# Graph-attention neighbour sums turned and broadcast by TensorE in float32, read by ScalarE, and the routing of batch 2 moved around the last graph norm

## The chip, the cores and the metric

One core of a Trainium2 chip runs the whole program. Its engines are TensorE (PE, matrix products), VectorE (DVE), ScalarE (ACT), GpSimd (POOL) and SyncE (SP, which here only issues DMAs). Each takes its own instructions in order and waits on semaphores for the others. The metric is the device time in microseconds (us).

## The reference

A decoder layer over 4 batches of 256 tokens with 256 features, in float32:

```
x = layernorm(x + attention(x))             # 32 query heads, 8 key heads, causal, rope
x = layernorm(x + graph(ctx, adjacency=x))  # two graph-attention layers
x = layernorm(x + experts(x))               # 8 experts, the 2 best of each token
# one graph-attention layer, 8 heads of 32:
feat = einsum('nf,hfo->hno', h, W)
attn_self, attn_neigh = feat . a_self, feat . a_neigh      # one number per head and node
e = leaky_relu(attn_self[:, :, None] + attn_neigh[:, None, :], 0.2) + MASK_VAL * (1 - adj)
out = elu(softmax(e) @ feat + b)
```

The adjacency of the graph layers is the output of the attention block, and the experts are chosen from the output of the second norm.

## The kernel before

**Stages.** Attention of batches 0 and 1 comes first. Then a loop of 73 steps (`steps()`, written out once for each engine, with the same counter `k`) works through 64 units of graph attention. There are eight layers in the order of `LAYERS` (`li` 0 to 7; two layers for each batch), and a layer has 8 units: head pair `hp` times row tile `it`. `r` is `k % 8`. Attention of batches 2 and 3 and the splitting of the expert weights are placed into the same steps by tables (`S_STEP`, `T_STEP`, `V_STEP`, `W1_STEP`, `W2_STEP`, `X2_STEP`). After step 72 comes the routing of the last batch, then `tables()`, then 23 expert tiles, then the last norm.

**One unit.** PE's `spread_n(j)` broadcasts, for two units (j = unit / 2), the neighbour sums of two heads to all 128 partitions: two products with `delta` (a selector) as weights and `nT` (the turned neighbour sums) as the moving operand, into one of two banks `EB`. ACT's `fifth(j)` takes 0.2 times that bank. DVE's `mask_max(n)` makes the leaky relu and adds the mask. ACT's `gexp(n)` takes the exponential, POOL's `scale_p(n)` divides by the row sum, PE's `turn_p(n)` transposes, ACT's `pt_copy(n)` copies out, and PE's `agg` multiplies four units by the features. The exponentials sit in a ring of 5 buffers (`RING`).

**Once a layer.** At r = 5 of the layer before, PE's `self_neigh(li)` computes the self and neighbour sums (nodes on partitions, 16 columns). At r = 6 DVE's `sn_parts` scales the self sums and splits the neighbour sums into three bf16 parts; at the end of r = 6 PE's `turn_n` transposes these, and at r = 7 DVE's `n_turned` copies them to `nT` (24 rows: 3 parts of 8 heads). At the end of r = 7 PE runs `spread_n(4 * nxt)`, the first of the new layer; the second stands at the start of step r = 0. ACT's `fifth` of the new layer stands at the end of r = 7, ahead of `gexp` of the old layer's last unit.

**Two shared banks.** Small PE results go by turns into the banks `PB`; `bank_uses()` lists the uses, and a use waits until the one two places earlier has been read.

**Routing.** For batch b: PE `turn_x2`, ACT `copy_x2`, PE `logits`, DVE `route_logits`, ACT `route_exp`, DVE `route_choose`, PE `ranks`, DVE `route_slots`; then POOL `scatter` writes the rows to their places in memory (4 indirect DMAs for each batch). `tables()` turns the counts of all batches into the table `tab`, which the experts wait for. `pad` then writes 8 padding rows, four from SP, four from ACT; the first tile is loaded when all scatters and pads have landed.

**Order at the end.** `logits(2)` stands in step 66, ahead of `agg(7, 1)` of step 67. `route_choose(2)` stands in step 67, ahead of `elu_in(7, 1)` of step 68, and `route_slots(2)` ahead of the last `graph_norm(3)` in step 72. POOL clears `sel` and `brow` after its last scatter; ACT waits for that before it copies the bias rows, takes the high halves of two experts' second weights (`high_w2`) and issues its pads.

Of the kernel before, what the change touches and what calls it, by code (L numbers as in the profile page):

```python
# [14 lines left out]
P = 128  # L15
B, S, D = 4, 256, 256
N = B * S
T = N // P
# [79 lines left out]
def decoder_layer(nc, t, out):  # L98
    with ExitStack() as ctx:
# [88 lines left out]
        braw = carve([16, D])  # L188

# [20 lines left out]
        delta = sb("delta", [P, GH, P], BF16)  # L210
# [18 lines left out]
        nparts = sb("nparts", [P, 2, 3, GH], BF16)  # L229
        nrest = sb("nrest", [P, 2, GH])  # L230
        nT = sb("nT", [P, 2, S], BF16)
# [31 lines left out]
        tiles_e = sb("tiles_e", [P, E])  # L263
        base_e = sb("base_e", [P, E])
        end_e = sb("end_e", [P, E])
        tcl = sb("tcl", [P, TILES])
        te = sb("te", [P, TILES])
        tb = sb("tb", [P, TILES])
        trow = sb("trow", [P, TILES])
        last = sb("last", [P, 1])  # L270
        tab = sb("tab", [P, 2 * TILES + E], I32)
        padf = sb("padf", [P, E])
        zero = sb("zero", [P, ROW])
        selc = sb("selc", [16, E + 1])
        b1T = sb("b1T", [P, E * 8])
# [34 lines left out]
        sn_full, sn_read, nT_full, nT_read = (sem(n) for n in ("sn_full", "sn_read", "nT_full", "nT_read"))  # L310
        nparts_ready = sem("nparts_ready")
# [42 lines left out]

        def s_bank(b, k):
# [7 lines left out]
        def pb_wait(pe, *key):  # L363
# [7 lines left out]
            elif kind == "nT":  # L371
                pe.wait_ge(nT_read, at + 1)
# [31 lines left out]
        def _(sp):  # L404
# [18 lines left out]
            sp.dma_start(b1T[:, :], t["b1T"]).then_inc(rt_in, 16)  # L423
# [78 lines left out]
            sp.dma_start(braw, t["b2"]).then_inc(braw_in, 16)  # L502
            for e in range(E - 2, E):
# [51 lines left out]
        def _(pool):  # L555
# [19 lines left out]
            nc.gpsimd.tensor_copy(delta[0:24, :, :], bc(delta8[:, :], 2, P)).then_inc(consts_ready, 1)  # L575
# [3 lines left out]
            nc.gpsimd.memset(zero[:, :], 0.0).then_inc(ids_ready, 1)  # L579
            pool.wait_ge(ids_ready, 2)  # L580
            nc.gpsimd.tensor_copy(zero[:, D:D + 1], ids[:, T:T + 1]).then_inc(zero_ready, 1)
            nc.gpsimd.tensor_copy(x2e[:, :, D:D + 1], ids[:, 0:T].unsqueeze(2)).then_inc(ids_ready, 1)
            pool.wait_ge(ids_ready, 3)
# [40 lines left out]
            for n in range(UNITS):  # L624
# [11 lines left out]
                if 57 <= n < 61:  # L636
                    scatter(1, (n - 57) // 2, (n - 57) % 2)
            inverse_root(norm_x2(3), 2, 2)
            for b in range(2, B):
# [3 lines left out]
            pool.wait_ge(rt_in, 80)  # L643
# [26 lines left out]
            pool.wait_ge(x2_ready, B)  # L670
            nc.gpsimd.memset(sel[:, :, :], 0.0).then_inc(sel_clear, 1)
            nc.gpsimd.memset(brow[:, :], 0.0).then_inc(sel_clear, 1)
# [15 lines left out]
        def _(act):  # L688
# [79 lines left out]
            def steps():  # L768
                for k in range(STEPS):
# [28 lines left out]
                    if k - 4 in X2_STEP and k < UNITS or k == 67:  # L798
                        route_exp(X2_STEP[k - 4] if k < UNITS else 2)

# [10 lines left out]
            def copy_x2(b):  # L811
                act.wait_ge(x2_turned, b + 1)
                nc.scalar.activation(x2T[:, :, :], ps[:, OB, :].rearrange("p (a d) -> p a d", a=2), ACT.Copy
# [8 lines left out]
            for g in range(HKV):  # L822
                exps(0, g)
                if g == 5:
                    copy_feat(0)
# [7 lines left out]
            act.wait_ge(braw_in, 16)  # L833
# [31 lines left out]
        def _(dve):  # L865
# [125 lines left out]
            def sn_parts(li):  # L991

                dve.wait_ge(sn_full, li + 1)
                sn = ps[:, pb_bank("sn", li), 0:32].rearrange("p (t s h) -> p t s h", t=2, s=2)
                wait(dve, masked, 8 * (li - 1))
                wait(dve, nT_full, li)
                nc.vector.tensor_scalar(sself[:, li % 2], sn[:, :, 0, :], -0.8, None, ALU.mult)
                link(nc.vector.tensor_copy(nparts[:, :, 0, :], sn[:, :, 1, :]))
                nc.vector.tensor_tensor(nrest[:, :, :], sn[:, :, 1, :], nparts[:, :, 0, :], ALU.subtract).then_inc(sn_read, 1)
                dve.wait_ge(sn_read, li + 1)  # L1000
                link(nc.vector.tensor_copy(nparts[:, :, 1, :], nrest[:, :, :]))
                nc.vector.tensor_tensor(nparts[:, :, 2, :], nrest[:, :, :], nparts[:, :, 1, :], ALU.subtract
                                        ).then_inc(nparts_ready, 1)

            def n_turned(li):
                dve.wait_ge(nT_full, li + 1)
                wait(dve, nb_full, 4 * (li - 1))
                if li == 0:
                    dve.wait_ge(consts_ready, 9)
# [691 lines left out]
```

## Time and profile before

| what | us |
|---|---|
| median of 3 runs | 631.04 |
| lowest and highest of them | 627.12, 631.25 |
| the profiled execution | 628.02 |
| span of the profiled execution | 626.1 |
| busy: PE, DVE, ACT, POOL | 432.8, 417.3, 300.6, 262.1 |

Busy times are of one execution, whose span leaves out 1.9 us of its own time. An engine that is busy for two thirds of the span can still set the end of one stage and wait in another, so the shares must be read stage by stage.

### The profile page before, as it was taken

The numbers are of one execution on the slowest core, as the hardware profiler recorded it, in microseconds if no ns is written. First come the engines' busy times: TensorE is split into PE (matmuls) and PEld (weight loads), VectorE is DVE, ScalarE is ACT, GpSimd is POOL, SyncE is SP. The second block draws the span as 40 slices with busy tenths as digits, with TensorE's granted clock in tenths as the row PEclk, the third lists the DMA queues.
The fourth block names the chain that finished last, engine by engine and source line by source line (L and its number), as shares of the span: only waits on it lengthen the run. The fifth ranks groups of instructions, "written<-read, shape, count | busy, mean of one in ns | idle before, by whom it ended". The sixth has DMA issues, their size and how long they took to land.

```text
span 626.1 us, 12529 instructions
## 1 busy us (share of the span) xinstructions
PE 432.8 (69%) x4017; PEld 287.0 (46%) x4018; DVE 417.3 (67%) x1116; ACT 300.6 (48%) x752; POOL 262.1 (42%) x324
## 2 busy tenths in 40 slices
PE   5745877596677886659965665444119999999930
PEld 3512344244444554435543443222117887788820
DVE  4949546547689678998478997935544565565527
ACT  1310531275166993548838585631127556665610
POOL 6000000147266685647669799991400221222112
PEclk9958799599766998879976756555559999999985
DMA  8331200062002323000009100000654666566433
GB/s 235 93 87 35 64 2 1 31 179 67 28 1 71 125 82 131 2 2 1 3 7 343 56 17 18 17 17 1 203 213 175 248 235 228 222 243 243 168 96 132
DMA packets 34681, 64.52 MB, mean 103 GB/s; under 512 B 4788, under 2 KB 27140, under 8 KB 31300
## 3 DMA queue, kind: packets, MB, share of 16 engines
q1 hardware_dynamic: 31384, 57.70, 27.9%
q0 software_dynamic: 1872, 5.13, 2.3%
q10 hardware_dynamic: 1380, 1.12, 0.6%
q8 instruction: 24, 0.39, 0.3%
q14 instruction: 21, 0.17, 0.1%
HBM read 30.49 MB, written 9.20 MB: 63 GB/s over the span
## 4 chain that ended last, share of the span: by engine, by line
PE 40%; DVE 23%; POOL 11%; ACT 8%; issue 7%; DMA 7%; SPq 2%; ACTq 1%; POOLq 0%; DVEq 0%
PE ps L1606 9%; DVE w L931 6%; POOL work L621 6%; PE ps L1381 5%; PE ps L1619 5%; ACT w L721 3%; POOL x_rows L610 3%; PE ps L1621 3%; DVE work L1018 2%; PE ps L1399 2%; POOL grv L618 2%; ACT work L737 2%; PE ps L1455 2%; DVE work L1025 2%; DMA KS<-k_parts 2%
## 5 line engine op out<-in xcount | busy, mean ns | idle before, releaser
L621 POOL TENSOR_SCALAR work<-work,grv 128x256 f32<-128x256 f32 x128 | 142.6, 1124 | 6.3
L931 DVE TENSOR_REDUCE w<-ps 128x2 f32<-128x512 f32 (+1 forms) x96 | 63.1, 686 | 39.9 <-PE ps L1315 35.5
L618 POOL TENSOR_TENSOR grv<-psums,mone 128x2 f32<-128x2 f32 x64 | 48.6, 760 | 72.0 <-ACT work L737 71.6
L1455 PE MATMUL ps<-ident,work 128*128 128x128 f32 x256 | 54.9, 354 | 30.0 <-POOL work L621 25.7
L849 ACT ACTIVATE work<-ps,b1T 128x128 f32<-128x128 f32 x184 | 52.1, 365 | 44.4 <-PE ps L1606 43.7
L721 ACT ACTIVATE w<-ps 128x512 f32<-128x512 f32 x96 | 54.2, 604 | 37.1 <-PE ps L1354 25.3
L746 ACT ACTIVATE work<-ps 128x512 f32<-128x512 f32 x64 | 38.4, 600 | 62.6 <-PE ps L1455 62.6
L1018 DVE SCALAR_TENSOR_TENSOR work<-ps,sself,work 128x256 f32<-128x256 f32 x128 | 55.6, 475 | 19.2 <-ACT work L731 18.9
L737 ACT ACTIVATE work<-work,mx 128x256 f32<-128x256 f32 x128 | 63.9, 507 | 9.3 <-DVE mx L1025 9.0
L1217 DVE TENSOR_TENSOR work<-work 128x512 f16<-128x512 f32 x46 | 31.8, 692 | 45.7 <-ACT work L854 45.7
L1619 PE MATMUL ps<-w,work 128*128 x184 | 61.1, 379 | 0.2 <-DVE work L1217 0.2
L1455 PEld LDWEIGHTS ps<-ident,work 128*128 128x128 f32 x256 | 39.6, 183 | 42.0 <-POOL work L621 34.2
L590 POOL TENSOR_SCALAR vare<-mv 128x2 f32<-128x2 f32 x12 | 3.0, 252 | 127.2 <-DVE mv L955 127.2
L1025 DVE CUSTOM_DVE_ANT_0 work<-work 128x256 f32<-128x256 f32 x128 | 51.9, 442 | 2.2
L650 POOL CAST work<-selc 16x128 f16 x23 | 6.4, 279 | 107.1 <-DVE dest L1212 90.3
L1621 PE MATMUL ps<-w,work 128*128 x184 | 50.2, 273 | 0.0
L1381 PE MATMUL ps<-w 128*32 128x128 f32 (+1 forms) x1024 | 47.9, 330 | 3.2 <-ACT w L721 1.7
L1381 PEld LDWEIGHTS ps<-w 128*32 128x32 f32 x1024 | 29.7, 110 | 23.9 <-ACT w L721 7.1
L1606 PE MATMUL ps<-work,KS 128*128 128x128 f16 x576 | 35.8, 225 | 1.4 <-DMA KS<-w 1.4
L1320 PE MATMUL ps<-ident_b,maskS 128*128 128x256 bf16 x64 | 19.4, 303 | 23.6 <-DVE w L931 22.8
L1606 PEld LDWEIGHTS ps<-work,KS 128*128 128x128 f16 x576 | 34.8, 101 | 1.9 <-DMA KS<-w 1.7
L1606 PE MATMUL ps<-work 128*128 128x128 f16 x528 | 31.3, 219 | 0.0
(195 smaller groups left out, 902.5 us busy)
## 6 DMA issues: line engine op xcount, KB each, us to landing
w<-in_w SPq DMA_DIRECT2D x14, 1024.0 KB, 6.9
KS<-w SPq DMA_DIRECT2D x12, 1024.0 KB
work<-w SPq DMA_DIRECT2D x11, 1024.0 KB, 4.6
work<-x_rows SPq DMA_DIRECT2D x23, 129.0 KB, 2.0
work<-in_w SPq DMA_DIRECT2D x2, 1024.0 KB, 8.2
w<-y_rows SPq DMA_DIRECT2D x8, 256.0 KB, 4.3
q_parts<-w SPq DMA_DIRECT2D x8, 192.0 KB, 2.8
w<-q_parts SPq DMA_DIRECT2D x8, 192.0 KB
```

Source lines behind the costliest of these rows:

```text
L618: nc.gpsimd.tensor_tensor(grv[:, n % 2, :], psums[:, n % RING, :], mone[:, :], ALU.pow).then_inc(recip_ready, 1)
L621: ins = nc.gpsimd.tensor_scalar(es[:, n % RING, i, :], es[:, n % RING, i, :], grv[:, n % 2, i:i + 1], None, ALU.mult)
L721: nc.scalar.activation(PT[:, g % 2, u, :], ps[:, SB[k % 2], :], ACT.Exp, scale=SCALE).then_inc(t_free, 1)
L737: ins = nc.scalar.activation(es[:, n % RING, i, :], es[:, n % RING, i, :], ACT.Exp, scale=-1.0, bias=mx[:, n % RING, i:i + 1], accum_out=p ...
L931: nc.vector.tensor_reduce(o, ps[:, s_bank(b, k), :].rearrange("p (h j) -> p h j", h=w), AX.X, ALU.max, negate=True).then_inc(s_free, 1)
L1018: ins = nc.vector.scalar_tensor_tensor(out=es[:, n % RING, i, :], in0=ps[:, EB[n // 2 % 2], S * i:S * i + S], scalar=sself[:, li % 2, it, ...
L1025: ins = nc.vector.tensor_tensor_reduce(out=es[:, n % RING, i, :], in0=es[:, n % RING, i, :], in1=Mt[:, b % 2, it, :], scale=1.0, scalar=3. ...
L1381: ins = nc.tensor.matmul(ps[32 * i:32 * i + 32, OB, S * part + P * kt:S * part + S], w, pt, start=(c == 0 and kt == 0 and part == 0), stop ...
L1455: ins = nc.tensor.transpose(ps[:, pb_bank("p", n), c0:c0 + 128], es[:, n % RING, i, 128 * jt:128 * jt + 128], ident[:, :])
L1606: ins = nc.tensor.matmul(ps[:, 2 + 2 * par + half, P * f:P * f + P], w[:, k, ws, c0:c0 + P], xp[:, par, k, xs, :], start=(k == 0 and xs == ...
L1619: nc.tensor.matmul(ps[:, 6 + par, :], gp[:, par, 0, k, :], w[:, at:at + 2 * D], start=(k == 0), stop=(k == 7), skip_group_check=True)
L1621: nc.tensor.matmul(ps[:, 6 + par, 0:D], gp[:, par, 1, k, :], w[:, at:at + D], start=False, stop=False, skip_group_check=True)
```

## The change

`self_neigh` no longer makes the neighbour sums with nodes on partitions: it makes them already turned (8 rows, one for each head, 256 columns), with the attention vectors as weights and the node features as the moving operand, beside the self sums (now 8 columns for each row tile). ACT's `copy_sn` reads both at r = 6. `sn_parts`, `turn_n`, `n_turned` and their bank use go. `delta` and `nT` are float32, so the products of `spread_n` are float32 ones. The tables of the routing and `zero` now lie in `delta`'s memory, and `b1T` in a work area, so `zero` is filled after the last `spread_n`, and `b1T` is loaded late. POOL's clears of `sel` and `brow` stand before its last scatters. `logits(2)` stands in step 67 behind `agg(7, 1)`, `route_logits(2)` in step 69, and `route_choose(2)`, `ranks(2)` and `route_slots(2)` behind the last graph norm, between the pieces of the routing of batch 3, which gets a bank of its own.

```
-    uses = [("mt", 0), ("sn", 0), ("feat", 0), ("nT", 0), ("mt", 1)]
+    uses = [("mt", 0), ("sn", 0), ("feat", 0), ("mt", 1)]
...
-        if k % 8 == 6 and nxt < len(LAYERS):
-            uses.append(("nT", nxt))
...
-        delta = sb("delta", [P, GH, P], BF16)
+        delta = sb("delta", [P, GH, P])
...
-        nT = sb("nT", [P, 2, S], BF16)
+        nT = sb("nT", [P, 2, S])
...
+        def route_bank(b):
+
+            return (OB, SB[0])[b % 2]
...
             sp.wait_ge(x2_ready, B)
             sp.dma_start(braw, t["b2"]).then_inc(braw_in, 16)
+            sp.dma_start(b1T, t["b1T"]).then_inc(braw_in, 16)
...
+            pool.wait_ge(nb_full, 4 * len(LAYERS))
+            nc.gpsimd.memset(zero[:, :], 0.0).then_inc(ids_ready, 1)
...
             inverse_root(norm_x2(3), 2, 2)
+            pool.wait_ge(x2_ready, B)
+            nc.gpsimd.memset(sel[:, :, :], 0.0).then_inc(sel_clear, 1)
+            nc.gpsimd.memset(brow[:, :], 0.0).then_inc(sel_clear, 1)
             for b in range(2, B):
...
+                    if r == 6 and li + 1 < len(LAYERS):
+                        copy_sn(li + 1)
...
+            def copy_sn(li):
+                act.wait_ge(sn_full, li + 1)
...
+                bank = pb_bank("sn", li)
+                nc.scalar.activation(sself[:, li % 2], ps[:, bank, 0:2 * GH].rearrange("p (t h) -> p t h", t=2), ACT.Copy, scale=-0.8)
+                nc.scalar.activation(nT[0:GH, li % 2, :], ps[0:GH, bank, S:2 * S], ACT.Copy).then_inc(sn_read, 1)
...
-                    if r == 6 and li + 1 < len(LAYERS):
-                        sn_parts(li + 1)
-                    if r == 7 and li + 1 < len(LAYERS):
-                        n_turned(li + 1)
+                    if k == 69:
+                        route_logits(2)
...
                     if r == 0 and li >= 2 and LAYERS[li - 2][1] == 1:
-                        if k == STEPS - 1:
-                            route_slots(2)
                         graph_norm(LAYERS[li - 2][0])
...
-                    if k == 66:
-                        route_logits(2)
-                    if k == 67:
-                        route_choose(2)
...
             steps()
+            route_choose(B - 2)
             route_logits(B - 1)
+            route_slots(B - 2)
             route_choose(B - 1)
             route_slots(B - 1)
             tables()
...
+                for k in range(kt):
+                    rows = ctxT[:, S * b:S * b + S] if L == 0 else h1T[:, k, :]
+                    nc.tensor.matmul(ps[0:GH, bank, S:2 * S], wa(k)[:, GH:2 * GH], rows, start=(k == 0), stop=(k == kt - 1))
                 for it in range(2):
                     for k in range(kt):
-                        ins = nc.tensor.matmul(ps[:, pb_bank("sn", li), 16 * it:16 * it + 16], src(k, it), wa(k),
+                        ins = nc.tensor.matmul(ps[:, bank, GH * it:GH * it + GH], src(k, it), wa(k)[:, 0:GH],
                                                start=(k == 0), stop=(k == kt - 1))
...
-                    if r == 6 and nxt < len(LAYERS):
-                        turn_n(nxt)
...
-                    if k == 66:
+                    if k == 67:
                         logits(2)
-                    if k == 68:
-                        ranks(2)
...
             turn_x2(B - 1)
             logits(B - 1)
+            ranks(B - 2)
             ranks(B - 1)
```

PE around the start of layer 6 (steps 45 to 48), before: L1416 is `self_neigh(6)`, L1455 `turn_p`, L1434 `turn_n`, L1466 `agg`, L1445 `spread_n`, L1546 the first product of `ranks(0)`.

```order
L1416 MATMUL ps<-wa,work 128x16 x4
L1455 MATMUL ps<-ident,work 128x128 x4
L1434 MATMUL ps<-ident_b,nparts 24x128 x2
L1455 MATMUL ps<-ident,work 128x128 x4
L1466 MATMUL ps<-work 32x256 x8
L1445 MATMUL ps<-nT,delta 128x256 x2
L1546 MATMUL ps<-chosen,before 128x8
```

The same place of PE now: L1394 and L1397 are `self_neigh(6)`, L1427 `turn_p`, L1438 `agg`, L1417 `spread_n`.

```order
L1394 MATMUL ps<-work,wa 8x256 x2
L1397 MATMUL ps<-wa,work 128x8 x4
L1427 MATMUL ps<-ident,work 128x128 x8
L1438 MATMUL ps<-work 32x256 x8
L1417 MATMUL ps<-nT,delta 128x256 x2
L1514 MATMUL ps<-chosen,before 128x8
```

The transpose of the parts is gone, two products of 256 columns stand ahead of the small ones, and the transposes of two units follow each other directly.

PE at the end of the steps, before: L1390 is `turn_x2`, L1538 `logits`, L1466 `agg(7, 1)`, L1546 to L1550 `ranks(2)`, L1478 the transpose of the last layer's output.

```order
L1390 MATMUL ps<-ident,x2e 128x128 x4
L1455 MATMUL ps<-ident,work 128x128 x4
L1538 MATMUL ps<-gw,KS 128x8 x4
L1466 MATMUL ps<-work 32x256 x8
L1546 MATMUL ps<-chosen,before 128x8
L1547 MATMUL ps<-chosen,before 128x8
L1548 MATMUL ps<-chosen,ones_b 128x8
L1549 MATMUL ps<-chosen,ones_b 128x8
L1550 MATMUL ps<-chosen,ones_b 128x8
L1478 MATMUL ps<-ident,work 128x128 x4
```

And now: L1366 is `turn_x2`, L1438 `agg(7, 1)`, L1506 `logits`, L1450 the transpose of the last layer's output, L1514 the first product of `ranks(2)`.

```order
L1366 MATMUL ps<-ident,x2e 128x128 x4
L1427 MATMUL ps<-ident,work 128x128 x4
L1438 MATMUL ps<-work 32x256 x8
L1506 MATMUL ps<-gw,KS 128x8 x4
L1450 MATMUL ps<-ident,work 128x128 x4
L1366 MATMUL ps<-ident,x2e 128x128 x4
L1506 MATMUL ps<-gw,KS 128x8 x4
L1514 MATMUL ps<-chosen,before 128x8
```

`logits(2)` moved behind `agg(7, 1)`, and `ranks(2)` behind `logits(3)`.

DVE between the choice for batch 2 and the last graph norm, before: L1122 ends `route_choose(2)`, L1033 and L1036 are `elu_in(7, 1)`, L1045 is `elu_out`, L982 to L955 the sum and statistics of `graph_out(3)`, L1127 starts `route_slots(2)`.

```order
L1122 TENSOR_TENSOR chosen<-oh 128x16
L1033 TENSOR_SCALAR work<-ps,bT 128x256
L1036 TENSOR_SCALAR work<-work 128x256
L1045 SCALAR_TENSOR_TENSOR work<-work 128x256
L982 TENSOR_TENSOR x2e<-ps,x 128x2x256
L951 BN_STATS stats<-x2e 128x6 x2
L955 BN_AGGR mv<-stats 128x2 x2
L1127 TENSOR_TENSOR pos<-ps,run 128x16
```

And now: L1019 and L1022 are `elu_in(7, 1)`, L1031 `elu_out`, L1075 to L1080 `route_logits(2)`, L989 `graph_out(3)`, L968 the last graph norm, L1084 starts `route_choose(2)`.

```order
L1019 TENSOR_SCALAR work<-ps,bT 128x256
L1022 TENSOR_SCALAR work<-work 128x256
L1031 SCALAR_TENSOR_TENSOR work<-work 128x256
L1075 TENSOR_TENSOR lg<-ps,gb 128x16
L1078 TENSOR_REDUCE lmax<-lg 128x2
L1079 TENSOR_TENSOR lg<-lg,lmax 128x16
L1080 COPY lmax<-lmax 128x2
L989 TENSOR_TENSOR x2e<-ps,x 128x2x256
L958 BN_STATS stats<-x2e 128x6 x2
L962 BN_AGGR mv<-stats 128x2 x2
L968 TENSOR_SCALAR x2e<-x2e,mv,rstd 128x256 x2
L1084 TENSOR_REDUCE lsum<-prob 128x2
```

The choice for batch 2 left the place ahead of the last elu and now follows the last graph norm.

## Rows read from the trace of the kernel before

**Rows 1.** The page: granted TensorE clock in 40 slices of the span, in tenths.

```profile
PEclk9958799599766998879976756555559999999985
```

**Rows 2.** Busy time by stretch: start:end, length, PE, PEld, DVE, ACT, POOL; clock, DMA.

```profile
200.00:240.00 40.00, 33.86 (x408) 19.82 (x407) 29.29 (x73) 34.64 (x76) 31.02 (x28) 0.97 0.34 122
400.00:423.00 23.00, 10.33 (x49) 6.66 (x49) 11.20 (x37) 8.58 (x25) 21.36 (x25) 0.50 0.06 23
```

**Rows 3.** Chain that ended last, PE products: start, us, what (xrecords).

```profile
111.78 3.78 PE ps L1399 x8
...
355.32 1.74 PE ps L1425 x8
```

**Rows 4.** The same chain: `spread_n` pairs on it.

```profile
133.69 0.22 PE ps L1445 x2
...
187.72 0.54 PE ps L1445 x2
...
203.62 0.34 PE ps L1445 x2
...
286.92 0.54 PE ps L1445 x4
...
354.15 0.39 PE ps L1445 x2
```

**Rows 5.** Timeline, PE and ACT: `spread_n(22)`, `turn_p` behind `sn_parts`, and small ACT reads.

```profile
332.13 0.59 PE L1445 MATMUL ps<-nT,delta 128*128 128x256 bf16 x2 [2.74 <-DVE work L1018]
...
280.66 1.09 PE L1455 MATMUL ps<-ident,work 128*128 128x128 f32 x4 [1.73 <-DVE nrest L999]
...
282.52 1.08 PE L1455 MATMUL ps<-ident,work 128*128 128x128 f32 x4 [0.40 <-ACT work L746]
...
276.43 0.36 ACT L726 ACTIVATE w<-ps 64x256 bf16<-64x256 bf16 x1
```

**Rows 6.** The chain: last piece of `sn_parts(1)`, and POOL taking over.

```profile
151.74 0.41 DVE nparts L1002
...
360.54 0.72 POOL grv L618
```

**Rows 7.** Timeline of the tail, all engines, 424 to 462 us.

```profile
424.09 0.60 ACT L746 ACTIVATE work<-ps 128x512 f32<-128x512 f32 x1 [2.02 <-PE ps L1455]
425.23 1.88 PE L1538 MATMUL ps<-gw,KS 128*128 128x8 f32 x8 [1.18 <-ACT KS L813]
427.04 1.94 PE L1466 MATMUL ps<-work 128*32 128x256 f32 x16
428.22 0.17 DVE L1107 TENSOR_REDUCE lsum<-prob 128x2 f32<-128x16 f32 x1 [0.28 <-ACT prob L818]
431.30 0.48 DVE L1033 TENSOR_SCALAR work<-ps,bT 128x256 f32<-128x256 f32 x1
...
437.25 0.74 DVE L961 TENSOR_SCALAR x2e<-x2e,mv,rstd 128x256 f32<-128x256 f32 x2
...
441.82 0.17 DVE L1098 TENSOR_TENSOR lg<-ps,gb 128x16 f32<-128x16 f32 x1 [3.84 <-PE ps L1538]
...
446.44 0.17 DVE L1127 TENSOR_TENSOR pos<-ps,run 128x16 f32<-128x16 f32 x1 [0.39 <-PE ps L1550]
...
447.57 0.17 DVE L1134 CAST slot<-slotf 128x4 int32<-128x4 f32 x1
...
452.32 0.46 DVE L1159 CAST tab<-padf 128x8 int32<-128x8 f32 x1
...
453.45 0.41 ACT L837 ACTIVATE work<-work 16x256 f16<-16x256 f32 x1 [10.28 <-POOL work L672]
453.83 3.72 SPq L398 DMA_DIRECT2D x_rows<-zero  x4
456.16 2.47 ACTq L398 DMA_DIRECT2D x_rows<-zero  x3
461.79 0.37 SPq L515 DMA_DIRECT2D work<-x_rows  x1
```

More of the change, by code:

```diff
@@ L188, in decoder_layer @@
         braw = carve([16, D])
+        b1T = carve([P, E * 8])
         W1f = w1[:, :, :, :].rearrange("p e k f -> p (e k f)").bitcast(F16)
@@ L262, in decoder_layer @@
         big, big2 = (work[:, TILES * E * i:TILES * E * (i + 1)].rearrange("p (a e) -> p a e", a=TILES) for i in range(2))
[L263 to L273, printed above, removed]
+        carve = carver(delta[:, :, :].rearrange("p h n -> p (h n)"))
+        tcl, te, tb, trow = (carve([P, TILES]) for _ in range(4))
+        last = carve([P, 1])
+        tiles_e, base_e, end_e = (carve([P, E]) for _ in range(3))
+        tab = carve([P, 2 * TILES + E], I32)
+        padf = carve([P, E])
+        zero = carve([P, ROW])
         selc = sb("selc", [16, E + 1])
-        b1T = sb("b1T", [P, E * 8])
         qd = nc.dram_tensor("q_parts", (B, 2, 3, 8, 16, S), BF16, kind="Internal").ap()
@@ L797, in steps @@
                         copy_x2(X2_STEP[k - 1])
-                    if k - 4 in X2_STEP and k < UNITS or k == 67:
+                    if k - 4 in X2_STEP and k < UNITS or k == 70:
                         route_exp(X2_STEP[k - 4] if k < UNITS else 2)
+            def copy_sn(li):
+                act.wait_ge(sn_full, li + 1)
+                if li == 0:
+                    act.wait_ge(consts_ready, 9)
+                wait(act, masked, 8 * (li - 1))
+                wait(act, nb_full, 4 * (li - 1))
+                bank = pb_bank("sn", li)
+                nc.scalar.activation(sself[:, li % 2], ps[:, bank, 0:2 * GH].rearrange("p (t h) -> p t h", t=2), ACT.Copy, scale=-0.8)
+                nc.scalar.activation(nT[0:GH, li % 2, :], ps[0:GH, bank, S:2 * S], ACT.Copy).then_inc(sn_read, 1)
             def copy_feat(li):
@@ L812, in copy_x2 @@
                 act.wait_ge(x2_turned, b + 1)
-                nc.scalar.activation(x2T[:, :, :], ps[:, OB, :].rearrange("p (a d) -> p a d", a=2), ACT.Copy
+                nc.scalar.activation(x2T[:, :, :], ps[:, route_bank(b), :].rearrange("p (a d) -> p a d", a=2), ACT.Copy
                                      ).then_inc(x2T_ready, 1)
@@ L824, in _ @@
                 if g == 5:
+                    copy_sn(0)
                     copy_feat(0)
@@ L989, in graph_norm @@
                 dve.wait_ge(x2_ready, b + 1)
[L991 to L1009, printed above, removed]
-                nc.vector.tensor_copy(nT[0:24, li % 2], ps[0:24, pb_bank("nT", li), 0:S // 2].bitcast(BF16)).then_inc(nT_read, 1)
             def mask_max(n):
@@ L1125, in route_slots @@
                 dve.wait_ge(rank_ready, b + 1)
-                link(nc.vector.tensor_tensor(pos[:, :, :], ps[:, OB, 0:2 * E].rearrange("p (t e) -> p t e", t=2),
+                link(nc.vector.tensor_tensor(pos[:, :, :], ps[:, route_bank(b), 0:2 * E].rearrange("p (t e) -> p t e", t=2),
                                              bc(run[:, :], 1, 2), ALU.add))
-                nc.vector.tensor_tensor(run[:, :], run[:, :], ps[:, OB, 2 * E:3 * E], ALU.add).then_inc(ranks_read, 1)
+                nc.vector.tensor_tensor(run[:, :], run[:, :], ps[:, route_bank(b), 2 * E:3 * E], ALU.add).then_inc(ranks_read, 1)
                 link(nc.vector.tensor_tensor(pos[:, :, :], pos[:, :, :], bc(stride_e, 1, 2), ALU.add))
@@ L1171, in _ @@
             normalise(0, 0)
-            sn_parts(0)
             for g in range(2, HKV):
                 maxima(1, g)
-                if g == 5:
-                    n_turned(0)
             maxima_parts(1)
@@ L1427, in features @@
                 ins.then_inc(feat_full, 1)
-            def turn_n(li):
-                pe.wait_ge(nparts_ready, li + 1)
-                pb_wait(pe, "nT", li)
-                dst = ps[0:24, pb_bank("nT", li), 0:S // 2].bitcast(BF16)
-                for it in range(2):
-                    ins = nc.tensor.transpose(dst[:, 128 * it:128 * it + 128], nparts[:, it].rearrange("p a h -> p (a h)"),
-                                              ident_b[:, :])
-                ins.then_inc(nT_full, 1)
             def spread_n(j):
                 li, hp = j // 4, j % 4
-                pe.wait_ge(nT_read, li + 1)
+                pe.wait_ge(sn_read, li + 1)
                 if j < 2:
@@ L1530, in turn_x2 @@
                 pe.wait_ge(x1_ready, B)
-                wait(pe, ranks_read, b)
-                turn(ps[:, OB, :], x2[:, 2 * b:2 * b + 2, :]).then_inc(x2_turned, 1)
+                wait(pe, ranks_read, b - 1)
+                turn(ps[:, route_bank(b), :], x2[:, 2 * b:2 * b + 2, :]).then_inc(x2_turned, 1)
             def logits(b):
@@ L1568, in _ @@
                     scores(1, g - 3)
-                if g == 7:
-                    turn_n(0)
             for g in range(6, HKV):
```

46 lines of the change are left out of this document (19 added, 27 removed).

## The prediction

> **What bounds the kernel now.** I first read the chain of work that ended last. It changes its engine with the stage, so the change has to be weighed stage by stage. Up to about 150 us PE's own queue is the path: a `spread_n` pair there stands on the chain between products [rows 4]. From there to 360 us the path passes between DVE, PE and ACT every few microseconds. In the stretch of 200 to 240 us both ACT and PE are nearly full, 34.6 and 33.9 us of 40 [rows 2]. From 360.54 us on [rows 6] POOL carries the path to the last unit: 21.4 us busy of 23 between 400 and 423, while PE is busy for 10.3 and has only half its clock [rows 2]. What PE, ACT or DVE gain or lose behind 360 us is covered by POOL until its last unit; what they lose ahead of it shifts everything. Behind 423 us comes a tail in which one short operation waits for the next [rows 7], then the expert tiles, whose code does not change and which I leave as they are.
>
> **The spread products.** A float32 product of 256 columns takes 1.74 / 4 = 0.435 us at the full 2.4 GHz (eight records are four products) and 3.78 / 4 = 0.945 us at half of it [rows 3]. A bf16 pair takes 0.22 us at full clock [rows 4], so about 0.44 at half. A pair in float32 therefore costs 0.65 us more at full clock and 1.45 at half. There are 32 pairs, 26 of them (j = 0 to 25) ahead of the point where POOL takes over. I followed the chain past each of the 26:
> - On the path with nothing beside them: j = 2 and 3 (as in the first row of that group), 8, the two that follow each other at 286.92 (16 and 17), 18, 19, and the two around 354.15 (24 and 25). Nine pairs at full clock: 9 x 0.65 = 5.85. The pair at 187.72 (j = 7) meets a clock that is just changing (0.54 us for a pair [rows 4]); I take +1.0.
> - Partly covered: j = 1 (PE has 0.5 us of waiting for ACT behind it), +0.3; j = 6 at half clock, 0.4 us of cover, +1.0; j = 22, the first of [rows 5], also at half clock, whose following `turn_p` holds up ACT's copy and with it `fifth`, +1.2. Together 2.5.
> - Covered, 13 pairs: they stand beside attention's norms or DVE's row maxima (j = 0, 4, 5, 12 to 15, 20, 21, 23) or in PE gaps of over a microsecond behind ACT's exponentials (9, 10, 11). If that cover is too thin each costs up to 0.65 or 1.45.
>
> Sum of the pairs: +9.35 us. Bounds: +5.85 if all that I call partly covered is hidden and j = 7 too, about +23 if none of the 26 is covered (18 x 0.65 + 8 x 1.45).
>
> **The sums, already turned.** `self_neigh` gains one product of 256 columns for a first layer and two for a second, 0.5 to 1.9 us of PE a time [rows 3]. At layer 0 it stands on the path, +0.5. At layer 2 it makes PE's transposes as late as DVE's `sn_parts` made them before, +0.2 net. At layer 6 it eats the gap that PE has ahead of the pair at 354.15. The others run beside DVE. Sum +0.7; bounds 0 and +3.
>
> **ACT's reads.** No row of before reads a [8, 256] float32 tile; a [64, 256] one takes 0.36 us, the last of [rows 5], and with the 16-column read I take 0.6 us a layer, between 0.3 and 0.8. Only layer 3's falls in the full stretch of ACT at 200 to 240 us [rows 2]; with one PE handover there that gets late, +0.95. `copy_sn` adds no wait of its own: everything of ACT's step behind it depends on PE work that stands behind `self_neigh` anyway. Queued behind it are `pt_copy` and attention's exponentials.
>
> **What goes away.** `sn_parts` costs DVE five operations and 0.9 to 1.3 us a layer, `n_turned` 0.3, `turn_n` 0.2 to 0.4 of PE. On the path: layer 1, where `sn_parts` is a link of the chain [rows 6] and the next one comes 0.75 us sooner, -0.75. Layer 4: `turn_p` waited 1.73 us, for DVE's read of the sums at the end, and the next `turn_p` (282.52) for a copy of the bank [rows 5]; ACT reads earlier and the bank's turn changes, -1.2. Layer 5: `sn_parts` ahead of `graph_out`, -0.8. Layer 0: -0.3. Sum -3.05; the rest stood beside PE or POOL. Bounds -1 and -5.
>
> **Up to 360 us:** 9.35 + 0.7 + 0.95 - 3.05 = +8.0 us.
>
> **The tail.** `agg(7, 1)` ran at 427.04 behind `logits(2)`, but its input was copied at 424.09 + 0.60 = 424.69 [rows 7]. Now it can start at 424.75 and end at 426.7. `elu_in` then starts at 426.8 in place of 431.30, since the choice for batch 2 (428.22 to 431.3) no longer stands ahead of it: 4.5 us earlier. `logits(2)`, 1.88 us, now fills PE from 426.7 to 428.6, and the transpose behind it is wanted at 428.6 too; `route_logits(2)` fits beside that transpose. So the last graph norm, ended at 437.99, ends at 433.5. The logits of batch 3 came 3.83 us behind it (441.82), in which DVE was idle; the choice for batch 2, 3.1 us, now fits in there. `route_slots(2)`, 1.3 us (446.44 to 447.74), was hidden behind POOL's root and now stands on the path, less 0.3 of ACT's exponential beside it: +1.0. With 0.1 for handovers, `tab` is ready 4.5 - 1.0 - 0.2 = 3.3 us sooner than 452.78. POOL's eight scatters of 1.26 us then run nearly back to back, from 439.6 to 449.7, just with the table. `zero`'s fill finds POOL idle ahead of the root; `b1T`'s load (0.4 us of SP's queue) shifts the weight loads behind it, which have over 5 us of slack.
>
> ACT waited 10.28 us for POOL's clears (453.45), so its two splits and pads came behind the table and its last pad stood later than SP's: ACT's three went out from 456.16 to 458.6, SP's four from 453.83 to 457.55 [rows 7]. With the clears early, ACT is done by then and SP's pads set the end: another -1.1. The first tile is loaded 4.4 us sooner than 461.79. Bounds -1 and -6.
>
> **Sum:** +8.0 - 4.4 = +3.6 us on the profiled execution's 628.02 gives 631.6. That execution lies 3.0 us under the median of 631.04, within the 4.1 us that the three runs span, so by the median it would be 634.6. I take the middle, 633. About 1% is what a measurement of this kernel can tell from no change.
>
> **The clock.** The digits fall to 5 to 7 in the slices after 156 and after 313 us, and stay at 5 from about 390 to 450 [rows 1]; PE is not full in these, 10.3 us of 23 in the one of [rows 2]. The longer products go into the first two of these places; none is left behind 400 us, so in the tail I expect no change. My sum leaves the clock as it is. The Trainium skill, "TensorE: Matmul & The Clock Gate", section "What's actually happening", says that the throttled clock is the default and that activity of the array releases it. By that rule, the trace agrees so far that the low digits go with a PE that waits; the same rule makes extra PE work partly pay for itself, which my sum does not count.
>
> **Rivals.**
> 1. *The clock rises.* If the float32 pairs keep PE's clock up where it fell between 156 and 350 us, two output projections of attention on the path shrink from 3.78 towards 1.74 us (-4), j = 6, 7 and 22 cost 0.65 at most (-2), and features and aggregates at half clock lose another 3 to 4. That is -10: 623. For it: the pairs are spread evenly through just those stretches. Against it: the falls come in gaps where PE waits over 2 us for DVE, which the change does not fill.
> 2. *The cover is too thin (slower).* The pair stands in PE's queue ahead of `turn_p`, and the ring of five buffers hands each delay on to DVE. If the 13 pairs that I call covered have under 0.65 us of slack, all 26 are on the path: 23 in place of 9.35, +14: 647. It decides where PE's gap behind a pair is shorter than the growth. Half of it gives 640.
> 3. *The tail gives nothing*, since the scatters or the weight loads set its end: -1 in place of -4.4: 636.5.
> 4. *The pairs are hidden* where I have them on the path, at half of their cost: 628.
>
> **Chances.** My forecast with its terms' bounds, 629 to 638: 0.48. Rival 1: 0.16. Rival 2, in full or in half: 0.18. Rival 3: 0.08. Rival 4: 0.10. Faster by over 1% (under 624.7) is nearly all of rival 1 and a little of 4: 0.18. Slower by over 1% (over 637.4) is rival 2 and the upper edge of the forecast and of 3: 0.24. Within 1%: 0.58. The range of 622 to 642 leaves out the far ends of 1 and 2.
>
> **What would show it.** In the profile after: `spread_n`'s chain pieces at 0.87 us a pair at full clock; DVE's first mask of a layer waiting for `fifth` longer than before; POOL reaching the state without gaps about 8 us later, near 368; from there to the last `scale_p` the same 62 us; `elu_in` 4.5 us sooner after the last `pt_copy`; `route_slots(2)` on the chain; ACT's two splits ahead of the table; and 32.7 us in place of 37.1 from the end of the last copy (424.69) to the load of the first tile (461.79). Wrong would make it: a clock at 9 in slices that show 5 to 7 now, or the state without gaps beginning over 12 us later.

## The result: faster by 0.7%, where a small loss was forecast

The changed kernel takes 625.59 us (median of 14 runs, 622.30 to 628.94), the kernel before on the same chip 630.32 (14 runs, 627.12 to 634.04): ratio 0.993, 95% interval 0.9909 to 0.9952. Two more sets of runs gave 626.15 (6 runs, ratio 0.9931) and 626.64 (12 runs, 0.9957). The forecast was 633, which is 3.6 us slower than before by its own sum; the medians show 4.7 us faster. The profiled execution has a span of 625.5 us.

The page of the profile after, its granted clock, against [rows 1]:

```profile
PEclk9959699799777999979977685765559999999985
```

To see which stage gained, I cut both traces at the same events: the first mask of unit 0, the first mask of unit 47, POOL's last reciprocal (unit 63), the load of the first expert tile, the end. Busy time by stretch, columns as in [rows 2], of the kernel before:

```profile
119.80:352.20 232.40, 175.67 (x1614) 107.17 (x1614) 175.69 (x479) 144.90 (x357) 143.65 (x158) 0.82 0.24 76
352.20:420.20 68.00, 35.35 (x204) 22.85 (x200) 54.48 (x172) 41.07 (x106) 60.22 (x60) 0.63 0.05 16
420.20:461.80 41.60, 11.53 (x62) 8.30 (x62) 21.84 (x88) 7.45 (x11) 12.56 (x18) 0.50 0.31 102
461.80:626.10 164.30, 131.86 (x1541) 106.44 (x1541) 89.54 (x247) 80.14 (x231) 32.43 (x52) 0.91 0.56 203
```

And after:

```profile
122.10:352.20 230.10, 185.35 (x1648) 116.28 (x1649) 169.40 (x446) 145.22 (x364) 141.84 (x156) 0.88 0.24 76
352.20:424.30 72.10, 42.30 (x238) 27.54 (x236) 53.51 (x165) 43.35 (x114) 64.30 (x62) 0.71 0.04 16
424.30:460.80 36.50, 11.35 (x62) 8.22 (x62) 21.49 (x88) 7.67 (x11) 16.67 (x20) 0.50 0.35 117
460.80:625.50 164.70, 132.21 (x1541) 106.75 (x1541) 89.58 (x247) 80.13 (x231) 32.43 (x52) 0.90 0.57 203
```

| stretch | forecast | measured |
|---|---|---|
| units 0 to 47 | +8.0 | -2.3 |
| unit 47 to unit 63's reciprocal (POOL carries it) | 0 | +4.1 |
| from there to the first tile | -4.4 | -5.1 |
| expert tiles | 0 | +0.4 |

The start of unit 0 moved too (119.8 to 122.1), and the change seems to have a part in that: the changed kernel has it at 121.9 and 120.0 in two more profiles, the kernel before at 119.5 in a second one; over all runs it lies at 120.0 to 122.1 with the new turn of the shared banks and at 117.7 to 120.3 with the old one. I have not followed why. Counted from the start of the program, unit 47's mask stands at 352.2 us in both, where +8.0 was forecast. The table repeats in the other profiles: the first stretch takes 229.1 and 230.0 us (before: 232.4 and, in a second profile, 234.2), the second 72.8 and 72.2 (before: 68.0 and 68.0). Only the tail came as forecast. PE works 9.7 us more in the first stretch, at a clock of 0.88 in place of 0.82, and the stretch is still shorter.

**Pairs.** The chain after, answering to [rows 3] and [rows 4]:

```profile
127.32 0.86 PE ps L1417 x4
...
158.56 3.78 PE ps L1375 x8
...
173.80 1.11 PE ps L1406 x4
179.23 1.71 PE ps L1417 x4
```

A float32 pair takes 0.86 us at full clock and 1.71 at half. The second output projection is still at half clock (3.78). Two products of `features` (1.11, four records) are now at the full clock; they stood at half in the chain before:

```profile
171.75 2.02 PE ps L1425 x4
```

**The tail**, timeline of the changed kernel, against [rows 7]:

```profile
428.18 0.60 ACT L740 ACTIVATE work<-ps 128x512 f32<-128x512 f32 x1 [2.02 <-PE ps L1427]
...
428.83 1.93 PE L1438 MATMUL ps<-work 128*32 128x256 f32 x16 [0.69 <-ACT work L740]
430.69 1.88 PE L1506 MATMUL ps<-gw,KS 128*128 128x8 f32 x8
430.83 0.48 DVE L1019 TENSOR_SCALAR work<-ps,bT 128x256 f32<-128x256 f32 x1 [7.56 <-PE ps L1438]
...
441.19 0.17 DVE L1075 TENSOR_TENSOR lg<-ps,gb 128x16 f32<-128x16 f32 x1 [0.58 <-PE ps L1506]
...
442.56 0.41 ACT L844 ACTIVATE work<-work 16x256 f16<-16x256 f32 x1
...
452.55 0.20 DVE L1136 CAST delta<-delta 128x8 int32<-128x8 f32 x1
...
453.78 3.73 SPq L391 DMA_DIRECT2D x_rows<-delta  x4
...
460.87 0.37 SPq L508 DMA_DIRECT2D work<-x_rows  x1
```

From the end of the last copy (428.78) `elu_in` stands 2.05 us off, before 6.61: 4.6 us sooner, forecast 4.5. ACT's split comes at 442.56, ten us ahead of the table. The first tile is loaded 32.1 us behind that copy, forecast 32.7, before 37.1.

### The profile page after: what moved, and what is told of

Read it like the earlier page. It is cut to its first block, busy times and chain, and to the rows that moved or that the text cites. A ratio compares the mean times of both kernels' runs of the same rounds, so it can differ in the third digit from the quotient of the medians.

```text
span 625.5 us, 12634 instructions
## 1 busy us (share of the span) xinstructions
PE 451.8 (72%) x4089; PEld 302.1 (48%) x4090; DVE 409.7 (66%) x1068; ACT 303.7 (49%) x768; POOL 268.4 (43%) x324
## 4 chain that ended last, share of the span: by engine, by line
PE 44%; DVE 23%; POOL 8%; ACT 8%; DMA 8%; issue 6%; SPq 3%; POOLq 0%; DVEq 0%; ACTq 0%
PE ps L1573 9%; DVE w L938 7%; PE ps L1357 6%; PE ps L1586 5%; POOL work L611 4%; ACT w L715 3%; PE ps L1417 2%; PE ps L1427 2%; PE ps L1588 2%; PE ps L1375 2%; DVE work L1004 2%; ACT work L731 2%; POOL x_rows L600 2%; POOL grv L608 2%; DMA y_rows<-work,dest 2%
## 5 line engine op out<-in xcount | busy, mean ns | idle before, releaser
L611 POOL TENSOR_SCALAR work<-work,grv 128x256 f32<-128x256 f32 x128 | 138.9, 1095 | 6.3
L608 POOL TENSOR_TENSOR grv<-psums,mone 128x2 f32<-128x2 f32 x64 | 51.2, 800 | 72.2 <-ACT work L731 71.9
L856 ACT ACTIVATE work<-ps,work 128x128 f32<-128x128 f32 x184 | 52.0, 364 | 44.2 <-PE ps L1573 43.5
L1427 PE MATMUL ps<-ident,work 128*128 128x128 f32 x256 | 49.0, 330 | 26.4 <-POOL work L611 26.2
L1427 PEld LDWEIGHTS ps<-ident,work 128*128 128x128 f32 x256 | 37.8, 171 | 37.3 <-POOL work L611 30.0
L647 POOL CAST work<-selc 16x128 f16 x23 | 10.1, 441 | 102.1 <-DVE dest L1188 80.7
L1417 PE MATMUL ps<-nT,delta 128*128 128x256 f32 x128 | 38.6, 436 | 8.1 <-DVE work L1004 8.1
L1417 PEld LDWEIGHTS ps<-nT,delta 128*128 128x128 f32 x128 | 25.3, 213 | 18.3 <-issue 15.2
```

The costliest lines, as they stand in the source:

```text
L608: nc.gpsimd.tensor_tensor(grv[:, n % 2, :], psums[:, n % RING, :], mone[:, :], ALU.pow).then_inc(recip_ready, 1)
L611: ins = nc.gpsimd.tensor_scalar(es[:, n % RING, i, :], es[:, n % RING, i, :], grv[:, n % 2, i:i + 1], None, ALU.mult)
L1417: ins = nc.tensor.matmul(ps[:, EB[j % 2], S * i:S * i + S], delta[:, 2 * hp + i, :], nT[:, li % 2, :], start=True, stop=True)
L1427: ins = nc.tensor.transpose(ps[:, pb_bank("p", n), c0:c0 + 128], es[:, n % RING, i, 128 * jt:128 * jt + 128], ident[:, :])
```

## The experiments

Eighteen runs beside the kernel before (medians 629.0 to 630.1 us by chip): fourteen new kernels, one of them twice, the changed kernel twice more, the kernel before once more. "Stretches" are those of the table above, first and second; each is read from one profile. The medians of one kernel differ by about a microsecond between chips and sets of runs, and single executions by up to 8 us, so differences of 3 us between two kernels are near the limit of what can be told.

**1. The two parts of the change apart.** Kernel before with the new order of the tail:

> The kernel before with only the tail of the change: logits of batch 2 behind the last aggregate, its choice and slots behind the last graph norm, the banks of the routing, POOL's clears early. Graph layers as before. Theory A (the graph part costs 8 us and the tail gives 4.4, as forecast): 4.4 us faster than before, ratio 0.993. Theory B (the graph part costs about nothing, and the measured gain of 4.7 us is the tail's): the same, 4 to 5 us faster. Theory C (the graph part gains by itself and the tail gives less): 0 to 2 us faster.

625.25 us, ratio 0.9913 (0.9891 to 0.9936). Stretches 232.2 and 68.0, as before; 36.6 us from unit 63's reciprocal to the tile. And the changed kernel with the old order of the tail:

> The kernel after with the tail's order put back to that of before, so the graph part of the change alone (float32 products, ACT's reads, moved memory). Theory A: 8 us slower than before, ratio 1.013, with POOL's state without gaps 8 us later. Theory B: 0 to 1 us slower. Theory C: 2 to 4 us faster.

629.23 us, ratio 0.999 (0.9964 to 1.0015). The tail makes the gain, 4.5 us; the graph layers, forecast at +8, come out even.

**2. The length of the pairs.** Changed kernel, `nT` and `delta` as one bf16 part (two of the three parts of the sums left out):

```diff
-delta[:, 2 * hp + i, :], nT[:, li % 2, :]
+delta_b[:, 2 * hp + i, :], nT_b[:, li % 2, :]
```

> The kernel after, but the turned neighbour sums and the selector are rounded to one bf16 part, so the 32 pairs are bf16 products (0.22 us a pair at full clock in place of 0.87); two of the three parts of the sums' precision are left out. Theory A: the pairs stand on the path for 9.4 us, so this is about 9 us faster than the kernel after, near 616 us, 0.979 of before. Theory B: it is within 2 us of the kernel after, 624 to 626 us, since the pairs are hidden or pay for themselves by PE's clock; if by the clock, the low-clock stretches between 156 and 350 us come back in its profile.

616.69 us; the changed kernel beside it 626.15 (ratio to before 0.9931). The float32 pairs cost 9.5 us; forecast 9.35. Stretches 223.7 and 67.9 against 230.0 and 72.2 (229.1 and 72.8 in the changed kernel's profile of the same chip): only 5.4 to 6.3 us of it stand ahead of unit 47, where I had put all, and 4.3 to 4.9 behind.

The same question from the other side, in the old structure (new tail, old round trip, each bf16 product four times):

```diff
-for i in range(2):
+for i in (0, 1) * 4:
```

> The kernel before with the new order of the tail alone, but each bf16 product of spread_n issued four times over (the same values written again), so that a pair fills PE for as long as the float32 pair does, while the sums still go through sn_parts, turn_n, n_turned and the old order of the banks. The tail alone gave 625.3 us. Theory R (the round trip of the sums through DVE and PE is what the change gave back, about 9 us, and the longer pairs cost their 9.4 us here too): about 634.5 us, 633 to 636.5. Theory K (the longer pairs raise PE's granted clock between 155 and 400 us, and that pays most of them back, whatever the round trip does): 625 to 629 us, with half clock for about 90 us between 120 and 394 us in place of 126. In between, both.

633.86 us, 8.6 above the kernel with the tail alone. Its windows:

```profile
120.00:356.80 236.80, 183.22 (x1752) 116.31 (x1752) 175.44 (x479) 145.12 (x357) 144.26 (x158) 0.87 0.24 74
356.80:429.70 72.90, 40.60 (x252) 28.41 (x248) 54.94 (x172) 40.93 (x106) 62.11 (x61) 0.66 0.04 15
```

The clock rises here as in the changed kernel (0.87), and the kernel is slower all the same. So the higher clock comes with PE's longer products and is no net gain: what it gives back is already in the 8.6. Theory R stands, K falls: the removed round trip gave about 8 us.

**3. What in the round trip.** DVE's six operations put back, on scratch data that nobody waits for:

```diff
+if r == 6 and li + 1 < len(LAYERS):
+    idle_parts(li + 1)       # five of 128 x 32
+if r == 7 and li + 1 < len(LAYERS):
+    idle_turned(li + 1)      # one of 24 x 256
```

> The changed kernel with six small operations put back on DVE where sn_parts and n_turned stood in layers 1 to 7 (they work on scratch data of their own; nobody waits for them but DVE), five of 32 columns and one of 256 on 24 rows, about 1.3 us of DVE a layer. The changed kernel gave 626.2 us. If what came back is DVE's time in a chain that DVE carries (theory D): 6 to 9 us slower, 632 to 635. If it is the wait for the turned sums, the banks' turn or the clock, and DVE had room there (theory R or K): under 2 us slower, 628 at most.

629.34 us, +3.2: between the two, DVE has neither full room nor none. The single executions lie between 624.7 and 632.9, so the size of this step is rough.

The old turn of the shared banks (a turn skipped where the turned sums stood):

```diff
-uses = [("mt", 0), ("sn", 0), ("feat", 0), ("mt", 1)]
+uses = [("mt", 0), ("sn", 0), ("feat", 0), ("nT", 0), ("mt", 1)]
```

> The changed kernel with a turn of the two shared banks skipped where the turned sums had theirs, so that every later tile of probabilities, features and turned output stands in the bank that it had before, and waits for the tenant that it had then. If the new turn of the banks gave several us (theory Q, as in layer 4, where turn_p waited for a copy of its bank): 629 to 632 us. If it gave nothing outside layer 4: 626 to 627.5.

631.69 us, +5.5. Repeated with a neighbour on one chip:

> The kernel with the old turn of the banks once more, beside after_third on one chip. If the 5.5 us are real: 631 to 632.5 us, 5 to 6 above after_third. If they were the draw of the clock on that chip: 626 to 629.

630.88 us, its neighbour 626.64 (a second repeat of the changed kernel, expected at 625.5 to 626.5): +4.2. It is real, but smaller. Both put back:

> The changed kernel with both put back: DVE's six small operations on scratch data, and the old turn of the banks. Alone they gave 629.3 and 631.7 us on a chip where the kernel before took 629.7. If these two are the whole of what the round trip's removal gave, and independent: 626 + 3.2 + 5.5 = 634.7, as the kernel with the old round trip and pairs of the same length (633.9). If they overlap, or the bank's 5.5 us are in truth a clock that fell elsewhere: 630 to 632.

630.62 us, +4.0: the two overlap, and DVE's work adds nothing that can be told to the old turn of the banks. Of the 8 us, the two make 4 together; the rest, 633.9 less 630.6 (from two chips, ratios to before 1.0071 and 1.0032), is what only the old route has, `turn_n` on PE and waits for DVE among it. In the trace of the kernel with the old route PE waits for DVE's operations of the round trip 3.3 us ahead of `turn_p`, 4.6 ahead of `turn_n` and 2.6 ahead of `spread_n`; in the changed kernel it waits 0.2 us for ACT's reads. So there is room for the rest in these waits, but no run takes them apart.

DVE in place of ACT as the reader of the new sums:

> The changed kernel (float32 pairs) with copy_sn's two reads done by DVE where sn_parts stood, in place of ACT. It keeps one handover and the new turn of the banks; DVE does 0.2 + 0.4 us a layer in place of 1.3 before. If the gain is DVE's time and the bank (theory H): between the changed kernel's 626 and the 629.3 of the run with all of DVE's work put back, 627 to 629, no longer wait for the bank. If it matters that ACT reads as soon as PE is done: 630 or more.

625.23 us, the changed kernel's time, below the 627 to 629 of theory H, and the rival of 630 fails. In the total it does not matter who reads them. The stretches did change in its profile (an execution of 627.42 us): 233.9 and 68.8 in place of 230.0 and 72.2.

**4. Two parts, 16 bits.** ACT writes a bf16 high part, DVE the low one where `n_turned` stood:

```diff
+nc.vector.tensor_tensor(nT_b[32:32 + GH, li % 2, :], ps[0:GH, pb_bank("sn", li), S:2 * S],
+                        nT_b[0:GH, li % 2, :], ALU.subtract).then_inc(sn_read, 1)
```

> The changed kernel with spread_n in bf16 again, of two parts stacked on rows 0 to 7 and 32 to 39: ACT writes the high part of the turned sums, and one DVE operation of 8 rows by 256, where n_turned stood, writes the low one. The two parts carry 16 bits of the sums where the three parts and the float32 product carried all 24. One part alone gave 616.7 us. The DVE operation is about 0.35 us a layer and puts one more handover (ACT to DVE to PE) ahead of the first pair of a layer. If the pairs' 9.4 us are won and DVE has room: 617 to 619 us. If the handover brings the old round trip back (theory R with the wait as its cost): 621 to 625.

633.73 us, above both expectations: 17 us more than with one part, for one DVE operation of 0.41 us a layer. Timeline at the end of layer 3:

```profile
280.19 0.36 ACT L809 ACTIVATE nT<-ps 8x256 bf16<-8x256 f32 x1
...
284.10 0.41 DVE L1004 TENSOR_TENSOR nT<-ps,nT 8x256 bf16<-8x256 f32 x1
...
284.66 1.94 PE L1440 MATMUL ps<-ident,work 128*128 128x128 f32 x8 [4.16 <-DVE nT L1004]
```

ACT had read the sums by 280.55; DVE, in program order behind `graph_out`, read them at 284.10; `turn_p` wanted the bank and stood 4.16 us. In the whole trace it stood 15.0 us for this read, in five places; in the kernel with one part there is no such read. One step earlier, and in fp16 (22 bits; 0.22 us a pair as bf16):

> The kernel of two parts again, with two edits: the DVE operation for the low part stands one step earlier, ahead of graph_out's addition and statistics, right where ACT's copy ends, and the two parts are fp16 in place of bf16 (11 bits each, 22 of the sums' 24 together; the same number of PE passes). In the run of two parts turn_p waited 4.16 us at 284.66 for DVE's read of the sums, because the tile of probabilities takes the bank in which the sums lay; the same at three layer ends, about 2.7 us each. Theory H (a shared bank held until a busy DVE comes to it is the price of the old round trip): PE's waits go and only 0.4 us of DVE a layer stays: 617.5 to 621 us. If it is the DVE operation itself or a third handover ahead of the first pair: 628 us or more.

624.01 us: more than half came back, but not the 617.5 to 621 of theory H. PE's waits for the read fell from 15.0 to 1.4 us; at the last layer end it was now DVE that waited:

```profile
345.99 1.88 PE L1410 MATMUL ps<-wa,work 128*128 128x8 f32 x8
...
348.38 0.41 DVE L1004 TENSOR_TENSOR nT<-ps,nT 8x256 f16<-8x256 f32 x1 [2.64 <-ACT nT L809]
```

An extra copy by ACT that frees the bank, and DVE working from the copy one step later:

```diff
+nc.scalar.activation(nT_f[0:GH, :], ps[0:GH, bank, S:2 * S], ACT.Copy).then_inc(sn_read, 1)
-                nT_b[32:32 + GH, li % 2, :], ps[0:GH, pb_bank("sn", li), S:2 * S], ...
+                nT_b[32:32 + GH, li % 2, :], nT_f[0:GH, :], ...
```

> Two fp16 parts (22 of the sums' 24 bits), but ACT now also copies the turned sums in float32 out of the bank (one more [8, 256] read, 0.36 us a layer), which frees the bank; DVE makes the low part from that copy where n_turned stood, and only spread_n waits for it. Against the kernel with the low part made ahead of graph_out (624.0 us), where DVE waited 3 us for self_neigh at the last layer end and PE for DVE at others. Theory H (what costs is whoever waits while the bank is held or the sums are late, not the operations): 617 to 620.5 us, no PE wait for nT ahead of a turn_p, 3 us gone between units 46 and 47. If the operation itself on DVE costs: 622 to 625.

620.82 us (0.3 above the range of H), ratio 0.9866 (0.9835 to 0.9897), with an operation more on ACT; no `turn_p` waits for DVE's operation any more, only one `spread_n`, 0.8 us. Of the 17 us, 13 went with the waits; the other 4, against one part alone, are not taken apart. So the wait was most of the cost.

**5. The tail's clears alone:**

> The kernel before with nothing but POOL's two fills (sel and brow) moved ahead of its last scatters. The forecast gave this 1.1 us of the tail's 4.4: ACT's pads no longer stand behind them. Theory of the forecast: 628.6 to 629.2 where the kernel before gives 629.7, the first tile's load 1.1 us sooner behind the table. Rival: the fills now stand ahead of the scatters and delay them: 629.7 or a little more.

628.28 against 628.98 us, ratio 0.9982 (0.9961 to 1.0003), not settled by the times. In the trace it takes 35.9 us from the end of the last copy to the tile's load, in place of 37.1 in [rows 7] and 37.0 in a second profile of the kernel before (an execution of 631.18 us): 1.1 to 1.2 us, as forecast.

**6. The second stretch.** Each split of a tile of w2 is one DVE operation of 2.28 us; five fall into the stretch. Before, four of them already met a POOL operation, as the one at 397.43 met a pair of scalings that take 1.83 alone, and POOL had nothing to do beside the one at 354.02:

```profile
354.02 2.27 DVE L919 SCALAR_TENSOR_TENSOR w<-w 128x2048 f16<-128x2048 f32 x1
356.23 0.72 POOL L618 TENSOR_TENSOR grv<-psums,mone 128x2 f32<-128x2 f32 x1 [3.02 <-ACT work L737]
...
396.23 4.19 POOL L621 TENSOR_SCALAR work<-work,grv 128x256 f32<-128x256 f32 x2
...
397.43 2.29 DVE L919 SCALAR_TENSOR_TENSOR w<-w 128x2048 f16<-128x2048 f32 x1
...
400.60 1.31 POOL L610 DMA_INDIRECT x_rows<-x2e,slot  x1 [0.18 <-issue]
```

After, all five meet one: a scaling falls into the first (3.23 us for two that take 1.83), and later a scatter:

```profile
353.78 2.29 DVE L926 SCALAR_TENSOR_TENSOR w<-w 128x2048 f16<-128x2048 f32 x1
354.53 3.23 POOL L611 TENSOR_SCALAR work<-work,grv 128x256 f32<-128x256 f32 x2
...
402.54 2.28 DVE L926 SCALAR_TENSOR_TENSOR w<-w 128x2048 f16<-128x2048 f32 x1
402.96 2.81 POOL L600 DMA_INDIRECT x_rows<-x2e,slot  x1 [0.18 <-issue]
```

The scatter ends at 405.77, 0.95 behind DVE's 404.82, and 0.96 is what a scatter takes alone in the tail: POOL stood still until DVE was done. The Trainium skill, "SBUF — State Buffer", section "SBUF: two separate sides", gives the reason: a DVE operation with two SBUF inputs and a GpSimd one share a port pair that is locked for the whole instruction. The trace agrees: POOL ends one operation's own time, 0.95 us, behind DVE.

How much of the +4.1 us this is can be read from the windows above. POOL is busy for 64.30 us of the stretch in place of 60.22, so its own busy time makes all of it. It has 62 operations there in place of 60: unit 46's reciprocal and one scaling, 1.65 us, now come behind unit 47's mask. About 2.4 us are left for the longer meetings. And the longer pairs need not cost this: in the kernel whose sums DVE reads (experiment 3), with the same float32 pairs, POOL is busy for 61.2 us and the stretch takes 68.8 (its first stretch is the longer one).

Quarters let POOL in between:

```diff
+for q in range(0, 8, 2):
+    ins = nc.vector.scalar_tensor_tensor(out=W2[:, e, q:q + 2, 1, :], in0=w2raw(e)[:, q:q + 2], ...
```

> The changed kernel with DVE's split of each tile of w2 (one operation of 128 x 2048, 2.28 us) issued as four of 128 x 512. In the profiles of the changed kernel the POOL operation that meets it takes 2.3 to 2.8 us in place of 0.72 to 1.0, at six places between 340 and 403 us, four of them in the stretch that POOL carries. Theory P (POOL stands still while such a DVE operation runs, and can slip in between two of them): no POOL operation over 1.6 us there, the stretch from unit 47's mask to unit 63's reciprocal 72.2 down to 67 to 69 us, total 621 to 624 where the changed kernel gives 626.6. Rival S (the two share a rate, whatever the length of an operation): the same stretch of 72 us, total 626 to 628, since DVE has three fixed costs more.

625.74 us; no operation of POOL there over 1.9 us (expected: 1.6), second stretch 70.3 us. That is 1.9 us less, not the 3 to 5 expected, and the first stretch of this profile is longer (232.9 in place of 230.0 and 229.1). The total lies 0.9 under the changed kernel's on that chip, which is within the spread: no gain is shown here. The lengths of the single operations speak for theory P, its size was too large. In the kernel of experiment 4:

> The kernel of two fp16 parts with the bank freed by ACT (620.8 us), with the same quarters. Its stretch from unit 47's mask to unit 63's reciprocal was 70.6 us, with one scatter of 2.80 us and two other POOL operations lengthened. Theory P: 617 to 619 us. Rival S: 620.5 to 622 us.

```profile
121.50:347.40 225.90, 172.04 (x1588) 104.81 (x1603) 172.32 (x453) 146.89 (x370) 140.86 (x156) 0.85 0.25 78
347.40:414.40 67.00, 39.18 (x222) 23.88 (x220) 55.76 (x182) 43.65 (x115) 60.44 (x62) 0.63 0.05 17
```

617.22 us, before 630.14: ratio 0.9809 (0.9774 to 0.9845), as theory P had it. Here the 3.6 us stand in the second stretch (67.0 in place of 70.6; the first 225.9 in place of 225.6). It beats both kernels and carries up to 22 of the sums' 24 bits. Quarters in the kernel before, which has such meetings too, were not run.

## Why the prediction was wrong, point by point

- **The pairs** (+9.35): right as a sum (9.5 and 8.6 measured), but by luck, since the place is wrong. By the kernel with four bf16 passes, 4.6 us of it stand ahead of unit 47, where I had all of it, and 4.9 behind it, where I had none. The pairs that I had at 16 and 17 to 19 cost 0.6 to 0.7 each, as forecast, `spread_n(22)` 1.2, as forecast; both against one bf16 part (with four bf16 passes `spread_n(22)` cost nothing). The units 8 to 16, with the pairs 6 and 7 that I priced at +2.0, took 0.8 us less than with one bf16 part (34.8 to 35.6), at a mean clock of 0.80 in place of 0.71; another profile of the same changed kernel had 0.95 and took 32.6. With four bf16 passes in the old structure they did take 2.0 more (38.8 to 36.8).
- **"What goes away"** (-3.05, with self_neigh and ACT's reads -1.4): the step that failed. The runs show -7.7 (633.9 to 626.2, on two chips whose medians of before agree). I priced it link by link, at the places where `sn_parts` stood on the chain, as if the rest of the program stayed where it was. DVE's operations ahead of the first mask of the next unit and the bank that the sums and their turned copy held cost where the chain did not name them; 4 us of the 8 are theirs by experiment. For the other 4 I have the old route as a whole, not its links.
- **"After 360 us covered by POOL"** (0): wrong by 4.1 us. POOL does carry that stretch, but its own time is not fixed: it depends on when DVE's splits of w2 fall, and every shift of the units moves that. By the rows of experiment 6 about 2.4 of the 4.1 us are longer meetings with the splits and 1.65 are work of unit 46 that came later; why POOL was late with unit 46 is not shown.
- **The tail** (-4.4): right, -5.0 to -5.1, by the steps as given (`elu_in` 4.6 for 4.5, clears 1.1). `route_slots(2)` cost 0.6 (the logits of batch 3 come 4.7 us sooner, the table 4.1), forecast 1.0. The sum in the prediction names 0.1 us for handovers and takes off 0.2, which changes nothing. The scatters did not start at 439.6 but at 443.47, behind `route_slots(2)`, and were still done with the table.
- **Clock unchanged:** wrong as a fact (0.82 to 0.88 between units 0 and 47), and rival 1's time of 623 is near the result, but its reason does not carry it. The output projections on the chain did not shrink, and the kernel with four bf16 passes had the same clock and lost. The Trainium skill, "TensorE: Matmul & The Clock Gate", section "What's actually happening", has activity of the array release the clock: by that rule, the trace agrees in the clock of the stretch, not in a gain of time.
- **Rivals 2 to 4.** Rival 2 fails: nothing showed all 26 pairs on the path. Rival 3 fails by the tail's 5.0. Rival 4, half of the pairs' cost hidden, is right for the stretch up to unit 47 (4.6 of 9.35) and wrong for the whole (8.6 to 9.5).

By stretches: +3.6 forecast, less 10.3 in the first, plus 4.1 in the second, less 0.7 in the tail, plus 0.4 behind it, gives -2.9. The two spans differ by only -0.6, since the start of unit 0 lay 2.3 us apart.

## What to carry to other kernels

A small handover (PE to DVE to PE to DVE) costs more than its operations: count how long it holds a shared bank and what stands behind its reader in program order, and let the engine that is free first empty the bank. Where one engine is said to cover a stretch, check what can lengthen that engine's own operations before a change ahead of it is called free. And cut a change that has two parts into runs of each before explaining their sum.

## What the runs showed of the hardware that I had not expected

- A DVE operation of 2.28 us with two SBUF inputs stops POOL's next operation until it ends, a scatter's issue (0.96 alone, 2.81 beside it) as much as a scaling; cut in four, it costs POOL at most about 0.9 us.
- Moving PE's passes from 2 to 8 a pair raised the clock of the whole stretch from 0.82 to 0.87 and did not pay: that kernel took 8.6 us longer. But for one and the same kernel the clock granted between units 8 and 16 was 0.80 in two profiles and 0.95 in a third, and the units took 34.7 and 32.6 us.
- ACT's read of 8 partitions by 256 in float32 takes 0.36 us, as long as the bf16 one of 64 partitions in [rows 5].
